# A written order for six streams of work, one norm in place of two, bounds by four heads, and four loads moved behind a barrier

**Profiler page.** One profiled execution on the slowest core, in us unless ns is written; L12 is line 12 of the kernel. 1 busy time (PEld: TensorE's weight loads), 2 busy tenths in 40 slices (PEclk: granted clock), 3 DMA queues, 4 the chain that ended last, 5 costly groups with the idle time before them and its releaser, 6 DMA issues.

```text
span 299.5 us, 4273 instructions; the slowest of 8 cores (294.9 to 299.5 us)
## 1 busy us (share of the span) xinstructions
PE 204.3 (68%) x1422; PEld 169.6 (57%) x1422; DVE 197.4 (66%) x539; ACT 187.9 (63%) x396; POOL 65.0 (22%) x182
## 2 busy tenths in 40 slices
PE   7699938999999967989100499200399200399996
PEld 7587806666667947979000499100399100399984
DVE  1665838094646766669999937999977999901211
ACT  1345731856679552435879979879986779982120
POOL 6221610405313052350022240012200012200000
PEclk9999995899999995999755589955599955599999
DMA  6459992000000000000000000000000000000000
GB/s 179 114 191 279 296 328 95 0 2 0 2 0 2 0 1 2 0 2 1 0 0 1 0 2 0 0 1 0 1 2 0 0 1 0 1 3 0 2 18 18
DMA packets 9062, 11.58 MB, mean 39 GB/s; under 512 B 1824, under 2 KB 7504, under 8 KB 9040
## 3 DMA queue, kind: packets, MB, share of 16 engines
q1 hardware_dynamic: 7504, 10.45, 11.4%
q10 hardware_dynamic: 1536, 0.86, 1.2%
HBM read 11.04 MB, written 0.26 MB: 38 GB/s over the span
## 4 chain that ended last, share of the span: by engine, by line
PE 44%; ACT 23%; DVE 11%; POOL 4%; issue 2%; ACTq 0%
ACT r_over L1113 17%; PE banks L870 9%; PE banks L692 8%; PE banks L1065 6%; PE banks L722 6%; DVE r_stats L1132 6%; PE banks L1182 5%; PE banks L893 3%; ACT r_scores L1103 3%; PE banks L1081 3%; PE banks L965 2%; POOL r_rv L939 2%; DVE r_top L1090 1%; ACT probs L706 1%; ACT lut_leaf L605 1%
## 5 line engine op out<-in xcount | busy, mean ns | idle before, releaser
L1113 ACT ACTIVATE r_over<-r_scores,r_nt 128x256 f32<-128x256 f32 x180 | 73.5, 495 | 12.2 <-POOL r_nt L1169 11.7
L1182 PE MATMUL banks<-ident,r_over 128*128 128x128 f32 x96 | 17.1, 347 | 76.0 <-ACT r_over L1113 76.0
L1182 PEld LDWEIGHTS banks<-ident,r_over 128*128 128x128 f32 x96 | 15.0, 181 | 77.8 <-issue 77.1
L1132 DVE BATCH_NORM_STATS2 r_stats<-r_over 128x6 f32<-128x512 f32 x72 | 44.1, 674 | 0.0
L706 ACT ACTIVATE probs<-banks 128x896 f32<-128x896 f32 (+2 forms) x24 | 19.3, 810 | 21.4 <-PE banks L696 14.7
L692 PE MATMUL banks<-qT,kT 64*128 64x256 f32 (+3 forms) x192 | 27.0, 400 | 4.7 <-PEq L78 4.7
L1160 POOL TENSOR_TENSOR r_s_sq<-r_s 128x8 f32<-128x8 f32 x24 | 4.8, 198 | 98.6 <-DVE r_s L1144 98.6
L1090 DVE MAX8 r_top<-banks 128x8 f32<-128x256 f32 x48 | 18.0, 417 | 9.8 <-PE banks L1081 9.8
L692 PEld LDWEIGHTS banks<-qT,kT 64*128 64x128 f32 x192 | 17.1, 207 | 13.1 <-issue 10.1
L1065 PE MATMUL banks<-r_scores,r_V 128*128 128x128 f32 x192 | 23.8, 282 | 0.0
L1065 PEld LDWEIGHTS banks<-r_scores,r_V 128*128 128x128 f32 x192 | 23.6, 201 | 0.1
(11 more groups left out here) (146 smaller groups left out, 404.7 us busy)
## 6 DMA issues: line engine op xcount, KB each, us to landing
x_ctx<-in_x_ctx SPq DMA_DIRECT2D x4, 256.0 KB, 6.6
w_gate<-in_w_gate SPq DMA_DIRECT2D x1, 1024.0 KB, 13.7
w_up<-in_w_up SPq DMA_DIRECT2D x1, 1024.0 KB, 13.5
w_down<-in_w_down SPq DMA_DIRECT2D x1, 1024.0 KB, 18.0
r_wq<-in_Wq SPq DMA_DIRECT2D x1, 1024.0 KB, 17.4
r_wo<-in_Wo SPq DMA_DIRECT2D x1, 1024.0 KB, 14.9
idx<-in_gate_idx SPq DMA_DIRECT2D x1, 688.0 KB, 17.9
idx<-in_up_idx SPq DMA_DIRECT2D x1, 688.0 KB, 11.5
```

The costliest lines, as they stand in the source:

```text
L1113: act.activation(self.over[:, h, :], self.S[:, h, :], ACT.Relu, bias=self.vec["nt"][:, h:h + 1]).then_inc(self.act_relu, 1)
L1132: dve.bn_stats(self.stats[:, h:h + 2, :].rearrange("p a b -> p (a b)"), over[:, h:h + 2, :].rearrange("p a b -> p b a")).then_inc(self.sta ...
L1182: last = pe.transpose(self.ps[:, self.bank(*use), (h % 2 * MC + c) * P:(h % 2 * MC + c + 1) * P], self.over[:, h, c * P:(c + 1) * P], self ...
```

**Old kernel.**

| what | before |
|---|---|
| median of 3 runs | 301.45 us (300.9 to 325.04) |
| profiled execution | 301.31 us, span 299.5 us |
| PE busy | 204.3 us (68%) |
| DVE (VectorE) busy | 197.4 us (66%) |
| ACT (ScalarE) busy | 187.9 us (63%) |
| POOL (GpSimd) busy | 65.0 us (22%) |
| chain that ended last | PE 44%, ACT 23%, DVE 11%, POOL 4%, issue 2% |

**Computes.**

```python
x = x + attention(layernorm(x))            # 8 heads, two softmax maps each: y1 - lambda * y2
x = x + down(silu(gate(n)) * up(n))        # n = layernorm(x), hidden 1024
Q = layernorm(layernorm(x), g, b) @ Wq.T   # retrieval, 8 heads of 128, 256 memories
for _ in range(3):                         # steps
    w = entmax15(xi @ K * beta)            # xi starts as Q
    xi = w @ V
x = x + xi @ Wo.T
x = x + ghost_ffn(layernorm(x))            # hidden 688, weights picked from a table of 16
```

**Modification.** The list scheduler is replaced by a written order: for each engine a string of runs (a attention, l table weights, x0 and x1 feed-forwards, norms and outputs of the tiles, r0 and r1 retrieval), each item taking the next part of its stream. The order inside a stream is as before. The two norms ahead of the retrieval become one formula with two GpSimd links in place of seven. The bounds are made for four heads at once. The output product takes its PSUM bank from the rotation of the retrieval's banks, so that its halves can be placed apart from what follows. Four loads are issued at the start of the second block instead of the end of the first.

```diff
-            sp.dma_start(g.r_wq[:, :, :], io["Wq"].rearrange("(k p) n -> p k n", p=P)).then_inc(g.r_loaded, DMA)
-            sp.dma_start(g.r_wo[:, :, :], io["Wo"].rearrange("(h d) c -> d h c", d=RD)).then_inc(g.r_loaded, DMA)
-            sp.dma_start(g.state_gb[:, 0, :], io["g_state"]).then_inc(g.state_loaded, DMA)
-            sp.dma_start(g.state_gb[:, 1, :], io["b_state"]).then_inc(g.state_loaded, DMA)
...
-        for n, (out, a, b, op) in enumerate(links):
-            if n:
-                pool.wait_ge(self.rstd_step, n)
-            pool.tensor_tensor(out, a, b, op).then_inc(self.rstd_step, 1)
+        pool.tensor_scalar(spread, var, 1.0 + LN_EPS, LN_EPS * LN_EPS, ALU.mult, ALU.add).then_inc(self.rstd_step, 1)
+        pool.wait_ge(self.rstd_step, 1)
+        pool.tensor_tensor(rstd, spread, power, ALU.pow).then_inc(self.rstd_step, 1)
...
+        if quad == 0:
+            group.await_bank(pe, "out")
         for h in range(4 * quad, 4 * quad + 4):
-            last = pe.matmul(self.ps[:, TILE_BANKS[self.t][0], 0:C], self.xi[:, h, :], self.g.r_wo[:, h, :],
+            last = pe.matmul(self.ps[:, group.bank("out"), 0:C], self.xi[:, h, :], self.g.r_wo[:, h, :],
                              start=h == 0, stop=h == RH - 1)
...
-        dve.wait_ge(self.top_done, 2 * number + 2)
-        dve.tensor_tensor(self.bound[:, heads, :], self.g.top_roots[:, :].unsqueeze(1).to_broadcast([P, 2, TOP]),
+        if pair % 2 == 0:
+            return
+        quad, heads = number // 2, slice(2 * pair - 2, 2 * pair + 2)
+        dve.wait_ge(self.top_done, 4 * quad + 4)
+        dve.tensor_tensor(self.bound[:, heads, :], self.g.top_roots[:, :].unsqueeze(1).to_broadcast([P, 4, TOP]),
                           self.top[:, heads, :], ALU.subtract).then_inc(self.bound_done, 1)
...
-WINDOW = {"pe": 0.0, "act": 0.25, "dve": 0.8, "pool": 0.8}
-URGENCY = {"lut": -83.4, 0: 21.7, (0, 0): 19.2, "attention": 25.5, 1: 15.1, (1, 0): 11.1}
...
+INTERLEAVED = {
+    "pe":
+        "a*32 x0 a*2 x0*2 a*8 x0*4 a*3 x0 a*2 x0 a*3 x0 a*3 r0 a r0 a r0*2 a r0*2 x1*10 r1*5 r0*3 r1 r0*7 r1*10 r0*10 "
+        "r1*10 r0*6 x0*2 r1*6 x0 x1*2 x0*5 x1 x0 x1*6",
+    "act":
+        "a*5 l*2 a*3 l*2 a*6 l a*2 l*2 a l a*4 x0 l*4 a*4 x0*2 l*4 x0 a x0 a*3 l a l*3 a x0 a*2 r0 a l*2 r0*3 x1 r0*2 x1 "
+        "r0*2 x1 r0*2 x1*2 l*2 r0*4 x1 r0*4 r1*2 r0*5 r1 r0 r1 r0 r1*2 r0*2 r1*2 r0 r1*2 r0*3 r1*4 r0*4 r1*4 r0*4 r1*5 "
+        "r0*2 r1*2 r0*2 r1 l*2 r1 r0*3 r1*4 r0*4 r1*4 r0*2 r1*4 r0 l*2 r1*4 r0*3 r1*4 r0 r1 r0 r1*2 r0*2 r1*2 r0 r1*4 "
+        "r0*3 r1*4 r0*4 r1*4 r0*4 r1 r0 r1 r0*2 r1*2 r0*2 r1*9 x0*4 x1*4",
+    "dve":
+        "l*4 a l*4 a*2 x0 l x0 l*7 x0 a x0 l*2 x0 l*2 x0*4 l*3 a l r0*2 a x1 r0 x1 r0*7 x1 r0*3 x1*3 r0*3 x1*2 r0*2 x1 "
+        "r0*4 l r0*6 l r0 r1*2 l r1*8 r0*2 r1 r0 r1*2 r0 r1*3 r0*6 r1*6 r0*6 r1*6 r0*6 r1 l r0*6 r1 r0 r1*15 r0*2 r1*6 "
+        "r0*3 r1*6 r0*5 r1 l*2 r0*6 r1*10 r0*6 r1*6 r0*6 r1*6 r0 r1*7 x0*2 l x0 x1 x0 x1*2 x0*3 x1*4",
+    "pool":
+        "l*8 x0 l*12 x0 x1 l*3 r0*4 l x1 r0*4 r1*4 r0*2 r1*2 r0*2 r1*2 r0*4 r1*4 l*4 r1*4 r0*4 r1*2 r0*2 r1*2 r0*2 r1*4 "
+        "x0 x1",
+}
```

More of the change, by code:

```diff
@@ L915, in __init__ @@
         self.x_stats, self.mean_var = mem.take(f"{name}_x_stats", [P, 6]), mem.take(f"{name}_mean_var", [P, 2])
-        self.rv = [mem.take(f"{name}_rv{n}", [P, 1]) for n in range(7)]
+        self.rv = [mem.take(f"{name}_rv{n}", [P, 1]) for n in range(2)]
         sem = lambda n: nc.alloc_semaphore(f"{name}_{n}")
@@ L929, in pool_rstd @@
     def pool_rstd(self, pool):
[L931 to L934, removed]
+        var, power, (spread, rstd) = self.mean_var[:, 1:2], self.g.power[:, :], [x[:, :] for x in self.rv]
         pool.wait_ge(self.aggr_done, 1)
-        for n, (out, a, b, op) in enumerate(links):
-            if n:
-                pool.wait_ge(self.rstd_step, n)
-            pool.tensor_tensor(out, a, b, op).then_inc(self.rstd_step, 1)
+        pool.tensor_scalar(spread, var, 1.0 + LN_EPS, LN_EPS * LN_EPS, ALU.mult, ALU.add).then_inc(self.rstd_step, 1)
+        pool.wait_ge(self.rstd_step, 1)
+        pool.tensor_tensor(rstd, spread, power, ALU.pow).then_inc(self.rstd_step, 1)
     def dve_norm(self, dve):
         dve.wait_ge(self.rstd_step, self.NORM_LINKS)
-        dve.tensor_scalar(self.norm_x[:, :], self.g.X[:, self.t, :], self.mean_var[:, 0:1], self.rv[6][:, :],
+        dve.tensor_scalar(self.norm_x[:, :], self.g.X[:, self.t, :], self.mean_var[:, 0:1], self.rv[1][:, :],
                           ALU.subtract, ALU.mult).then_inc(self.normed, 1)
@@ L960, in pe_out @@
     def pe_out(self, pe, quad):
-        group, of_group = [(group, n) for group in self.groups for n in range(group.QUADS)][quad]
-        pe.wait_ge(group.xi_ready, STEPS * group.QUADS + of_group + 1)
+        group, = self.groups
+        pe.wait_ge(group.xi_ready, STEPS * group.QUADS + quad + 1)
+        if quad == 0:
+            group.await_bank(pe, "out")
         for h in range(4 * quad, 4 * quad + 4):
-            last = pe.matmul(self.ps[:, TILE_BANKS[self.t][0], 0:C], self.xi[:, h, :], self.g.r_wo[:, h, :],
+            last = pe.matmul(self.ps[:, group.bank("out"), 0:C], self.xi[:, h, :], self.g.r_wo[:, h, :],
                              start=h == 0, stop=h == RH - 1)
@@ L984, in __init__ @@
         self.g, self.ps, self.ends, self.t = g, ps, ends, ends.t
-        self.heads, self.banks = HEAD_GROUPS[ends.t][n], GROUP_BANKS[ends.t][n]
+        self.n, self.heads, self.banks = n, HEAD_GROUPS[ends.t][n], RETRIEVAL_BANKS[ends.t]
         ends.groups.append(self)
@@ L1006, in __init__ @@
         self.turn_full, self.turn_taken = sem("turn_full"), sem("turn_taken")
-        self.uses = []
     def bank(self, *use):
-        return self.banks[self.uses.index(use) % len(self.banks)]
+        return self.banks[self.ends.uses.index((self.n, *use)) % len(self.banks)]
     def await_bank(self, pe, *use):
-        at = self.uses.index(use) - len(self.banks)
+        at = self.ends.uses.index((self.n, *use)) - len(self.banks)
         if at < 0:
             return
-        kind, *rest = self.uses[at]
+        n, kind, *rest = self.ends.uses[at]
+        user = self.ends.groups[n]
         if kind == "queries":
-            pe.wait_ge(self.xi_ready, rest[0] + 1)
+            pe.wait_ge(user.xi_ready, rest[0] + 1)
         elif kind == "retrieved":
-            pe.wait_ge(self.xi_ready, self.QUADS * (rest[0] + 1) + rest[1] + 1)
+            pe.wait_ge(user.xi_ready, user.QUADS * (rest[0] + 1) + rest[1] + 1)
         elif kind == "scores":
-            pe.wait_ge(self.base_ready, rest[0] * self.H + 2 * rest[1] + 2)
+            pe.wait_ge(user.base_ready, rest[0] * user.H + 2 * rest[1] + 2)
         else:
-            pe.wait_ge(self.turn_taken, rest[0] * self.PAIRS + rest[1] + 1)
+            pe.wait_ge(user.turn_taken, rest[0] * user.PAIRS + rest[1] + 1)
     def act_heads(self, k):
-        return ACT_WEIGHTS[self.H] if k == EVALS else ACT_HEADS[self.H]
+        return ACT_HEADS[k]
     def await_relu(self, engine, s, k, h):
@@ L1085, in dve_start @@
     def dve_start(self, dve, s, pair):
-        number, heads = s * self.PAIRS + pair, slice(2 * pair, 2 * pair + 2)
+        number = s * self.PAIRS + pair
         dve.wait_ge(self.scores_full, number + 1)
@@ L1207, in attention_parts @@
 def attention_parts():
     units = [(t, hp, n) for t in range(QT) for hp in range(Attention.PAIRS) for n in range(len(units_of(t)))]
-    cols = lambda t, hp, n: 2 * sum(2 * width(t, kt) for kt in units_of(t)[n])
-    taken, late = [], []
+    late = []
     def values(t, hp, n):
-        unit = (t, hp, n)
-        yield "pe", ("attn_values", *unit), cols(*unit) * COLUMN / 2, [("act", "attn_scores", *unit)] + (taken[-1:] if n == 0 else [])
+        yield "pe", ("attn_values", t, hp, n)
         if n < len(units_of(t)) - 1:
@@ L1216, in values @@
             return
-        yield "act", ("attn_values", *unit), 0.4, [("pe", "attn_values", *unit)]
-        taken.append(("act", "attn_values", *unit))
+        yield "act", ("attn_values", t, hp, n)
         if hp % Attention.PPG == Attention.PPG - 1:
-            turn = ("attn_turn", t, hp // Attention.PPG)
-            late.append([("pe", turn, 0.3, taken[-1:]), ("dve", turn, 1.1, [("pe", *turn)])])
+            late.append([(engine, ("attn_turn", t, hp // Attention.PPG)) for engine in ("pe", "dve")])
@@ L1222, in values @@
         if hp == Attention.PAIRS - 1:
-            late.append([("pe", ("attn_yT", t), 0.2, [("dve", *turn)]), ("act", ("attn_yT", t), 0.3, [("pe", "attn_yT", t)])])
-            late.append([("pe", ("attn_out", t), 0.9, [("act", "attn_yT", t)]), ("dve", ("attn_out", t), 0.35, [("pe", "attn_out", t)])])
+            late.append([("pe", ("attn_yT", t)), ("act", ("attn_yT", t))])
+            late.append([("pe", ("attn_out", t)), ("dve", ("attn_out", t))])
     for i, unit in enumerate(units):
-        yield "pe", ("attn_scores", *unit), cols(*unit) * COLUMN / 2 + 0.2, []
```

(158 more changed lines are left out.)

31 lines of the change are left out of this document (11 added, 20 removed).

**Effect.** Faster: a run takes 7.4% less time than it did.

The kernel after takes 279.0 us, median of four runs (278.52 to 282.79). The time over that of the kernel before is 0.9258, 95% interval 0.9228 to 0.9288: 7.4% faster, some 22 us. In some executions of every kernel some cores show a lower granted clock than the others and take longer; comparisons here leave those executions, or those cores, out.

The account below looks back on a forecast made before the run. TensorE was taken to bound feed-forwards and exchanges, VectorE and ScalarE the evaluations. Barrier 2.9, early start 9, exchanges 8 and norm 2 sum to 22 us, so 301.45 becomes 279 us, 80% range 269 to 290.

Parts of the forecast that it names:

- What bounds the kernel: Whole kernel: TensorE until both tiles' first feed-forward ends, VectorE and ScalarE in evaluations, TensorE in exchanges and the last feed-forward.
- Tile 0 starts 13 us sooner, worth 9: Retrieval start: tile 0's queries and scores ahead of tile 1's feed-forward begin evaluations about 13 us sooner, 9 us counted.
- Exchanges apart, worth 8, the smaller idle time of each: Between retrieval steps: one tile exchanges while the other evaluates, filling the smaller idle times, 3.8 and 4.1, about 8 us.
- The barrier, 2.9 us: End of first block: with four loads moved behind the barrier, ScalarE's last copy sets the start, 2.9 us less.
- The norm 2 us, the bounds nothing: Norms ahead of retrieval: five of seven GpSimd links spared, 2 us for both tiles; bounds by four heads: nothing.
- The output by halves, nothing of its own: Output product: halves move tile 0's products ahead of tile 1's last block, counted inside the exchanges' 8 us.
- The strongest way to the other side: Fixed order stalls both engines wherever one tile is late; start and exchange gains lost, 5 us more: 302 us; slower 0.03.

**Why the prediction came out right, and which of its steps did not.**

The main cause: the written order starts tile 0's retrieval 26.2 us ahead of tile 1's (7.7 before), while tile 1's first feed-forward fills TensorE, and then uses that lead to run one tile's exchange (TensorE's products between two retrieval steps) beside the other's evaluations (work of VectorE and ScalarE). From the moment tile 1 joined, with its first query product, until its last state the kernel took 119.2 us instead of 139.7, and tile 1 joined no later than before. Some 2 us of that difference come from the bounds by four heads, the rest from the order. Neither half of the order does it alone. The last four rows all have the norm, the bounds and the loads of the kernel after, and so has the second:

| tile 0 starts early | exchanges | second block's start to tile 1's join | join to its last state | time |
|---|---|---|---|---|
| no | together (kernel before) | 89.6 us | 139.7 us | 301.45 us |
| no | together | 88.1 us | 143.7 us | 303.92 us |
| yes | together | 87.1 us | 139.6 us | 298.02 us |
| no, tile 1 held back | apart | 109.1 us | 119.1 us | 297.92 us |
| no, tile 1 joins at once | apart | 86.3 us | 139.3 us | 297 to 299 us (estimate) |
| yes | apart (kernel after) | 87.3 us | 119.2 us | 279.0 us |

The second row can't be told from the first (over before 1.014, interval 0.993 to 1.036). Against it each half alone brings some 6 us, and both together 25. The predicted 279 us was met, and so was the direction. Its steps, one by one:

- *What bounds the kernel.* Right. VectorE and ScalarE bound the evaluations, and VectorE waited 18.5 us for TensorE between tile 1's join and its last state before; after the change 2.6.
- *Tile 0 starts 13 us sooner, worth 9.* It started 20.3 us sooner (107.43 against 127.75), because the new order also finishes tile 0's own first feed-forward earlier (state turned at 105.09, not 114.57), which I had not read from the order. As a term of its own the 9 us are not there: with the early start kept and the exchanges put back together the kernel took 298.02 us, which can't be told from the kernel before (over before 0.990, interval 0.979 to 1.001).
- *Exchanges apart, worth 8, the smaller idle time of each.* As a term of its own this one fails too: apart but with no early start the kernel took 297.92 us (over before 0.992, interval 0.988 to 0.997). The two terms were added as if they were independent, and this is the step of the prediction that failed. They are two halves of one mechanism. The idle time in an exchange can only be filled if the other tile stands in the middle of its evaluations, that is, if the tiles are apart in time; and a lead costs what it gains (23.8 us with VectorE busy for 14.6) unless other work hides it. That their sum, 17 us, came near the 16.7 us that the whole order brought (301.45 us to 284.71, with norm, bounds and loads as before) was luck: nothing in the two idle times says what the pair is worth. The count also left out the last exchange, where VectorE's one wait went from 9.0 to 1.7 us.
- *The barrier, 2.9 us.* Mis-sized. I read it off one core. Only the cores where SyncE's issuing outlasted ScalarE's copy gain, and the copy comes at another time on each core and in each execution. The mean over cores moved by 1.1 us, and with the loads ahead of the barrier again the kernel took 279.66 us, no measurable difference from 279.0.
- *The norm 2 us, the bounds nothing.* The norm nearly right, the bounds too low, in the new order: with norm, bounds and loads all put back it took 284.7 us, 5.7 more than the kernel after, while the loads alone brought no measurable part of it. With the norm of seven links TensorE stood waiting 1.1 us longer for tile 0's state and 1.5 us longer for tile 1's, 2.6 together. Another 2.1 us fall behind tile 1's join, where the bounds by two heads give VectorE 3.0 us more work. The last 1 us is not placed, and no run isolated norm or bounds. In the old order the same small parts brought nothing (303.92 us). What is saved on an engine counts only where that engine is what the stage waits for.
- *The output by halves, nothing of its own.* Not tested by itself; in none of the kernels does the last stage differ by more than 0.4 us.

The strongest way to the other side that I named, a fixed order that stalls both engines until start and exchanges gain nothing, did nearly occur, in the two orders with one half of the new order each: 298 us, not 302. So the sum was right partly because errors offset each other (the barrier some 2 us or more too high, norm and bounds together some 3 too low), and partly because two wrong terms added up to what their pair brought.

**What to carry to other kernels.**

Two equal streams that alternate between the same two kinds of engine can gain from being apart in time, and lose that gain when they are released together (here 26 us apart worked and 6 us did not, with 45 us from one exchange to the next before; no distance between was tried). Look for work on the other engine that hides the lead of one, and put the first stream ahead of it. When two changes share one mechanism, don't add their terms: ask what each is worth without the other. A barrier's cost must be read on all cores, since the engine that comes last at it is not the same on each.

**What the runs showed of the hardware.**

A short wait of TensorE cost more than its length. Before, it stood idle for 3.0 us ahead of tile 1's first feed-forward, and the granted clock of the next stretch was 0.54, near the lower of the two levels (1.2 of 2.4 GHz):

```profile
110.70:113.70 3.00, 0.00 (x0) 0.00 (x0) 1.88 (x5) 0.13 (x1) 2.69 (x8) 0.80 0.00 0
113.70:119.80 6.10, 5.92 (x28) 5.39 (x29) 4.05 (x10) 1.57 (x4) 0.67 (x1) 0.54 0.01 3
119.80:127.75 7.95, 7.95 (x59) 7.54 (x58) 4.60 (x11) 3.93 (x7) 2.72 (x4) 1.00 0.00 0
```

The first three groups of eight products took 2.02, 1.92 and 1.42 us there, later ones 1.06. After the change tile 0's scores fill the gap, the idle times are 0.76 and 0.56 us, the clock stays at 1.00 and the first group takes 1.13. From the start of the first group to that of the fourth it took 4.77 us before (115.05 to 119.82) and 2.75 after (118.78 to 121.53): 2.0 us beside the wait itself. With the order alone, norm and bounds as before, the first group takes 1.13 us too on the slowest core, behind a wait of 1.37 us; on core 6 of that execution, behind as long a wait, the third group took 1.82. With tile 0's retrieval put behind that feed-forward the wait of 3.0 us is back, and the first groups take 2.05 and 1.73 us. The Trainium skill ("TensorE: Matmul & The Clock Gate", Part 1, The HAM clock gate) says that the engine's default is the throttled clock and that activity releases it; by that rule the trace agrees, 0.54 right behind the idle stretch and 1.00 in the busy stretch that follows.
